# Rotated q by SBUF transfers, and v projected in column tiles, in a fused attention and FFN block

**Profile.** How to read it: one execution, slowest core, us unless ns; L and a number is a source line. 1 busy time by engine, 2 the same in 40 slices (tenths; PEclk the granted TensorE clock), 3 DMA queues, 4 the chain that set the end, 5 groups by cost and what they waited for, 6 DMA issues and landing times.

```text
span 1031.5 us, 16932 instructions
## 1 busy us (share of the span) xinstructions
PE 998.0 (97%) x5705; PEld 385.9 (37%) x5705; DVE 863.2 (84%) x1232; ACT 700.6 (68%) x1371; POOL 604.2 (59%) x907
## 2 busy tenths in 40 slices
PE   3899999999999999999999999999999999999997
PEld 2333334343433434333343433434343343434334
DVE  7889988989988797988979798897888879788861
ACT  1176776767777676767767677676767767677783
POOL 5647384574837647484664738557483764746253
PEclk9689999999999999999999999999999999999998
DMA  5420101112011110201111011111201112020000
GB/s 175 146 60 22 54 23 56 45 29 71 9 55 45 44 58 18 74 14 57 47 41 57 22 55 32 56 46 28 71 14 50 45 45 58 18 77 7 14 13 33
DMA packets 38697, 48.59 MB, mean 47 GB/s; under 512 B 18385, under 2 KB 25298, under 8 KB 38610
## 3 DMA queue, kind: packets, MB, share of 16 engines
q1 hardware_dynamic: 38274, 46.63, 15.0%
q10 hardware_dynamic: 336, 0.87, 0.2%
HBM read 33.59 MB, written 12.58 MB: 45 GB/s over the span
## 4 chain that ended last, share of the span: by engine, by line
PE 88%; DVE 6%; ACT 3%; issue 1%; DMA 1%; POOL 1%; POOLq 0%; SPq 0%; DVEq 0%
PE cps L587 23%; PE scT L575 21%; PE sc L562 19%; PE misc L529 7%; PE misc L551 4%; DVE negm L821 3%; PE misc L537 2%; ACT probs L690 2%; PE misc L501 2%; PE misc L516 2%; PE misc L542 2%; PE misc L503 1%; PE misc L495 1%; PE misc L490 1%; ACT xnT L665 1%
## 5 line engine op out<-in xcount | busy, mean ns | idle before, releaser
L821 DVE TENSOR_REDUCE negm<-sc 128x2 f32<-128x1024 f32 x512 | 608.0, 1214 | 113.9 <-PE sc L562 110.8
L690 ACT ACTIVATE probs<-scT 128x512 f32<-128x512 f32 x996 | 541.4, 595 | 216.2 <-PE scT L575 211.4
L575 PE MATMUL scT<-Q,K 75*128 75x512 bf16 x996 | 382.1, 384 | 3.7 <-ACT probs L690 2.5
L562 PE MATMUL sc<-K,Q 72*128 72x512 bf16 x1024 | 354.0, 387 | 6.9 <-DVE negm L821 4.1
L587 PE MATMUL cps<-probs,V 128*32 128x512 f32 x2048 | 273.3, 606 | 0.5 <-ACT probs L690 0.5
L575 PEld LDWEIGHTS scT<-Q,K 75*128 75x128 bf16 x996 | 97.8, 98 | 260.3 <-ACT probs L690 192.1
L562 PEld LDWEIGHTS sc<-K,Q 72*128 72x128 bf16 x1024 | 100.8, 99 | 94.1 <-DVE negm L821 21.8
L1032 POOL TENSOR_TENSOR hh<-hh,hmag 128x704 f32<-128x704 f32 x32 | 53.8, 1680 | 108.3 <-DVE hmag L776 108.3
L1043 POOL TENSOR_TENSOR hh<-gt,up 128x352 f32<-128x352 f32 x64 | 58.9, 929 | 65.0 <-DVE gt L851 54.0
L587 PEld LDWEIGHTS cps<-probs,V 128*32 128x32 f32 x2048 | 40.3, 108 | 91.0 <-ACT probs L690 56.4
L997 POOL TENSOR_SCALAR mp<-negm 128x16 bf16<-128x16 f32 x64 | 14.9, 233 | 101.0 <-DVE negm L821 100.3
(11 more groups left out here) (123 smaller groups left out, 1024.2 us busy)
## 6 DMA issues: line engine op xcount, KB each, us to landing
Q<-q_scr SPq DMA_DIRECT2D x64, 288.0 KB
q_scr<-qp SPq DMA_DIRECT2D x64, 96.0 KB, 1.9
K<-k_scr SPq DMA_DIRECT2D x90, 48.0 KB
x_all<-x SPq DMA_DIRECT2D x16, 256.0 KB, 6.2
rep<-d_scr SPq DMA_DIRECT2D x16, 256.0 KB, 3.3
out<-ob SPq DMA_DIRECT2D x16, 256.0 KB, 2.0
k_scr<-kp SPq DMA_DIRECT2D x48, 32.0 KB
Q<-mrow SPq DMA_DIRECT2D x64, 12.0 KB
```

Of the source, the lines that this page charges most:

```text
L562: nc.tensor.matmul(sc[:, q % NS, :], Q[0:KC, par, h, t * P:t * P + P], K[0:KC, par, h // GH, :], start=True, stop=True).then_inc(s_sc, 1)
L575: nc.tensor.matmul(transposed(b, e), K[0:KM, par, g, c * P:c * P + P], Q[0:KM, par, GH * g + j, :], start=True, stop=True).then_inc(s_scT, 1)
L690: nc.scalar.activation(probs[:, e % NP, :], transposed(b, e), ACT.Exp, scale=SCALE).then_inc(s_exp, 1)
L821: nc.vector.tensor_reduce(negm[:, g, col:col + 2], sc[:, q % NS:q % NS + 2, :], AX.X, ALU.max, negate=True).then_inc(s_max, 1)
```

**Timings so far.**

| | before |
|---|---|
| time, median of 3 runs | 1032.02 us (1031.75 to 1033.77) |
| profiled execution: its own time | 1033.36 us |
| its span | 1031.5 us |
| TensorE matmul busy | 998.0 us (97%) |
| TensorE weight loads | 385.9 us (37%) |
| VectorE busy | 863.2 us (84%) |
| ScalarE busy | 700.6 us (68%) |
| GpSimd busy | 604.2 us (59%) |
| chain that ended last | TensorE 88%, VectorE 6%, ScalarE 3% |
| mean granted TensorE clock | 0.985 of full speed |

**Computes.**

```python
xn = layernorm(x)
q = (xn @ Wq.T + bq).reshape(b, t, 16, 8)      # k, v: 4 heads of 8
q = q * cos + rotate_half(q) * sin             # rotate_half: [-x[1::2], x[::2]]
k = k * cos + rotate_half(k) * sin
probs = softmax(q @ k.T / sqrt(8))             # per head, 512 x 512
attn = (probs @ v) @ Wo.T + bo
ffn = fp4_linear(silu(fp4_linear(xn, w_gate)) * fp4_linear(xn, w_up), w_down)
out = x + attn + ffn
```

**Change tried.** The rotated q of every batch but the first is no longer projected. The rows of q are laid out by element of the head first, in an order (`PLACES`) in which the rotation is a move of whole groups of 16 partitions; four SBUF-to-SBUF transfers make `qs` from `qc`. VectorE now only adds the bias, and GpSimd multiplies by cosine and sine before it adds. The parts of q are stored by part instead of by head group, as soon as each is ready. v is projected in the k unit, in column tiles into columns 256 to 383 of the bank; VectorE adds its bias into `vT`, and the unit `v` is one transpose of `vT`, which VectorE copies out. The v weights are loaded from ScalarE's queue.

```diff
-FIRST_UNITS = {13: ("xnT", 2, 0), 15: ("k", 2, 0), 19: ("q", 2, 0), 21: ("qrot", 2, 0),
-               25: ("v", 2, 0), 29: ("mT", 1, 0)}
+FIRST_UNITS = {13: ("xnT", 2, 0), 15: ("k", 2, 0), 19: ("q", 2, 0), 23: ("v", 2, 0), 29: ("mT", 1, 0)}
+PLACES = [0, 1, 3, 7, 6, 4, 2, 5]
...
-        on = STAGE[kind] in st
+        on = STAGE[kind] in st and (kind != "qrot" or i == -2)
...
-            def store_q(b, g):
-                sp.wait_ge(s_qp, 3 * b + 3)
-                sp.dma_start(q_scr[g, :, :, :].rearrange("j r s -> r j s"),
-                             qp[32 * g:32 * g + 32, :, :]).then_inc(s_qw[g], 16)
+            def rotate_q(b):
+                sp.wait_ge(taken["q"], b + 1)
+                for to, fro, n in ((0, 16, 80), (80, 0, 16), (96, 112, 16), (112, 96, 16)):
+                    sp.dma_start(qs[to:to + n, :], qc[fro:fro + n, :]).then_inc(s_qrot, 16)
+
+            def store_q(b):
+                for g in range(KV):
+                    gate(sp, s_q[g], 16 * b)
+                for j in range(3):
+                    sp.wait_ge(s_qp, 3 * b + j + 1)
+                    sp.dma_start(q_scr[j, :, :], qp[:, j, :]).then_inc(s_qw[j], 16)
...
             def load_q(b, par, g):
-                sp.wait_ge(s_qw[g], 16 * (b + 1))
+                for j in range(3):
+                    sp.wait_ge(s_qw[j], 16 * (b + 1))
...
                     load_q(i + 1, 1 - par, 3)
+                if "A" in st:
+                    rotate_q(i + 2)
                 if "C" in st:
                     load_max(i, par, 2)
...
                 if kind == "k":
                     pe.wait_ge(taken["xnT"], b + 1)
                     if b == 0:
-                        pe.wait_ge(s_wk, 16 * 3)
+                        pe.wait_ge(s_wk, 16 * 5)
...
+                    for t in range(TT):
+                        last = nc.tensor.matmul(bank(kind, b)[32 * t:32 * t + 32, 2 * P:3 * P], wv[:, :],
+                                                xnT[:, t * P:t * P + P], start=True, stop=True,
+                                                tile_position=(0, 32 * t))
                     return last
                 if kind == "v":
-                    for t in range(TT):
-                        last = nc.tensor.matmul(bank(kind, b)[:, 32 * t:32 * t + 32], xnT[:, t * P:t * P + P],
-                                                wv[:, :], start=True, stop=True)
-                    return last
+                    pe.wait_ge(taken["k"], b + 1)
+                    return nc.tensor.transpose(bank(kind, b)[:, 0:P], vT[:, :], ident[:, :])
...
+                    else:
+                        nc.vector.tensor_scalar(qc[:, :], misc[:, :], bqs[:, 0:1], 1.0,
+                                                ALU.add, ALU.mult).then_inc(taken[kind], 1)
...
+                    last = nc.vector.tensor_scalar(vT[:, :], bank(kind, b)[:, 2 * P:3 * P], bv[:, 0:1], 1.0,
+                                                   ALU.add, ALU.mult)
                     last.then_inc(taken[kind], 1)
                 elif kind == "v":
                     gate(dve, s_vp, b)
-                    nc.vector.tensor_tensor(vstage[:, :, :],
-                                            bank(kind, b)[:, 0:TT * 32].rearrange("p (t n) -> p t n", t=TT),
-                                            bv[:, :, :], ALU.add).then_inc(taken[kind], 1)
+                    nc.vector.tensor_copy(vstage[:, :, :].rearrange("p t n -> p (t n)"),
+                                          bank(kind, b)[:, 0:P]).then_inc(taken[kind], 1)
...
             def split_q(b):
-                pool.wait_ge(taken["qrot"], b + 1)
+                pool.wait_ge(s_qrot, 4 * 16 * b)
+                nc.gpsimd.tensor_tensor(qc[:, :], qc[:, :], rq[:, 0, :], ALU.mult).then_inc(s_qturn, 1)
+                nc.gpsimd.tensor_tensor(qs[:, :], qs[:, :], rq[:, 1, :], ALU.mult).then_inc(s_qturn, 1)
+                pool.wait_ge(s_qturn, 2 * b)
                 nc.gpsimd.tensor_tensor(qs[:, :], qc[:, :], qs[:, :], ALU.add).then_inc(s_qadd0, 1)
```

More of the change, by code:

```diff
@@ L126, in before, with block_kernel @@
     return ("mT", i, 0) if i < NB else ("out", i - 2, 0)
-def block_kernel(nc, x, wqT, wqrT, wkkT, wvT, woT, bq2, bk2, bv_rows, bo_row, ctx_rows, w_ffn,
+def block_kernel(nc, x, wqT, wqrT, wkkT, wvT, woT, bq2, bk2, bv4, bo_row, ctx_rows, w_ffn,
                  rope_q, rope_k, eye, q_scr, k_scr, d_scr, out):
@@ L159, in block_kernel @@
         bks = sb("bks", [P, 2])
-        bv = sb("bv", [P, TT, 32])
+        bv = sb("bv", [P, 1])
         rq = sb("rq", [P, 2, S])
@@ L176, in block_kernel @@
         kp = sb("kp", [P, 3, P], BF16)
+        vT = sb("vT", [P, P])
         vstage = sb("vstage", [P, TT, 32])
@@ L254, in block_kernel @@
         s_mp = sem("m_parts_ready")
-        s_qw = [sem(f"q_parts_stored{g}") for g in range(KV)]
+        s_qrot = sem("q_rotated")
+        s_qturn = sem("q_turned")
+        s_qw = [sem(f"q_parts_stored{j}") for j in range(3)]
         s_kw = sem("k_parts_stored")
@@ L366, in _ @@
                 sp.dma_start(dst[:], src).then_inc(s_wk, 16)
-            for dst, src in ((wq, wqT), (wqr, wqrT), (bqs, bq2), (rq, rope_q), (wv, wvT), (bv, bv_rows)):
+            for dst, src in ((wq, wqT), (wqr, wqrT), (bqs, bq2), (rq, rope_q)):
                 sp.dma_start(dst[:], src).then_inc(s_w, 16)
@@ L394, in load_q @@
             def load_q(b, par, g):
-                sp.wait_ge(s_qw[g], 16 * (b + 1))
+                for j in range(3):
+                    sp.wait_ge(s_qw[j], 16 * (b + 1))
                 gate(sp, s_scT, TILES * (b - 2) + 16 * (g + 1))
                 sp.dma_start(Q[0:KC, par, GH * g:GH * g + GH, :],
-                             repeated(q_scr, g * 3 * 32 * S, 24, GH * S, GH * S, 3)).then_inc(s_q[g], 16)
+                             repeated(q_scr, g * GH * S, 24, H * S, GH * S, 3)).then_inc(s_q[g], 16)
             def body(i, par, st):
@@ L404, in body @@
                         store_k(0, j)
-                    for g in range(KV):
-                        store_q(0, g)
+                    store_q(0)
                     for g in range(KV):
@@ L414, in body @@
                         store_k(1, j)
+                    rotate_q(1)
                     load_max(0, 0, 0)
-                    for g in range(KV):
-                        sp.wait_ge(s_q[g], 16)
-                        store_q(1, g)
+                    store_q(1)
                     return
@@ L452, in body @@
                 if "A" in st:
-                    for g in range(KV):
-                        gate(sp, s_q[g], 16 * (i + 2))
-                        store_q(i + 2, g)
+                    store_q(i + 2)
                 if "O" in st:
@@ L499, in unit @@
                     if b == 0:
-                        pe.wait_ge(s_w, 16 * 6)
+                        pe.wait_ge(s_w, 16 * 4)
                     return nc.tensor.matmul(misc[:, :], wq[:, :], xnT[:, :], start=True, stop=True)
@@ L629, in _ @@
             nc.scalar.activation(warm[:, :], eps[:, :], ACT.Sqrt, bias=eps[:, 0:1])
+            for dst, src in ((wv, wvT), (bv, bv4)):
+                act.dma_start(dst[:], src).then_inc(s_wk, 16)
             act.dma_start(wf[:], w_ffn).then_inc(s_wf, 16)
@@ L830, in take @@
                     gate(dve, s_qp, 3 * b)
-                    nc.vector.scalar_tensor_tensor(qc[:, :], misc[:, :], bqs[:, 0:1], rq[:, 0, :],
-                                                   ALU.add, ALU.mult).then_inc(taken[kind], 1)
+                    if b == 0:
+                        nc.vector.scalar_tensor_tensor(qc[:, :], misc[:, :], bqs[:, 0:1], rq[:, 0, :],
+                                                       ALU.add, ALU.mult).then_inc(taken[kind], 1)
+                    else:
+                        nc.vector.tensor_scalar(qc[:, :], misc[:, :], bqs[:, 0:1], 1.0,
+                                                ALU.add, ALU.mult).then_inc(taken[kind], 1)
                 elif kind == "qrot":
@@ L837, in take @@
                     gate(dve, s_kadd, b)
+                    gate(dve, ready["v"], b)
                     for a in range(2):
@@ L941, in body @@
                         weight_scales()
-                        dve.wait_ge(s_wk, 16 * 3)
+                        dve.wait_ge(s_wk, 16 * 5)
                     if "S" in st and n in us and us[n][0] == "k":
                         weight_magic()
-                        dve.wait_ge(s_w, 16 * 6)
+                        dve.wait_ge(s_w, 16 * 4)
                     if "S" in st and n in us and us[n][0] == "q":
@@ L1012, in split_q @@
             def split_q(b):
-                pool.wait_ge(taken["qrot"], b + 1)
+                pool.wait_ge(s_qrot, 4 * 16 * b)
+                nc.gpsimd.tensor_tensor(qc[:, :], qc[:, :], rq[:, 0, :], ALU.mult).then_inc(s_qturn, 1)
+                nc.gpsimd.tensor_tensor(qs[:, :], qs[:, :], rq[:, 1, :], ALU.mult).then_inc(s_qturn, 1)
+                pool.wait_ge(s_qturn, 2 * b)
```

(17 more changed lines are left out.)

**After the run.** The kernel now needs 1.2% less time.

The changed kernel takes 1019.97 us (median of 4 runs, 1019.65 to 1021.25) beside 1031.9 us for the kernel before in the same comparison; the ratio is 0.9878, 95% interval 0.9866 to 0.989. That is 11.9 us less, where 22 us less was forecast, and 2 us above the forecast range of 1003 to 1018 us. The profiled execution after the change took 1019.65 us with a span of 1017.9 us. The profiled execution of before, at 1033.36 us, was 1.5 us above its median, so the two spans lie 13.6 us apart.

A forecast was written before the change was run, and what follows sets the result against it. TensorE, busy 97% of the span, was taken to bound the kernel; 0.87 + 0.89 us saved less 0.22 us gives 1.54 us per batch, over 14 batches 21.6 us, hence 1010 us, range 1003 to 1018.

The forecast's parts named there:

- The rotated projection: Pair with the rotated-q projection, steady part: left with a gate matmul alone, it falls from 4.43 to about 3.54 us, saving 0.89.
- plain pair: Pair of slots in the steady part with one gate or up matmul and one single transpose: 3.54 us.
- The v half: Pair holding the v projection: left with up plus one transpose, it falls from 4.41 to about 3.54 us, saving 0.87.
- The 0.22 us: Added cost in the k unit, which grows from 16 to 24 recorded column-tile matmuls: about 0.22 us per batch.
- until another engine becomes the limit: Steady part: a unit that disappears shortens its pair directly, up to the point where an engine other than TensorE limits.
- VectorE loses a wide operation and gains a narrow one: VectorE, counted as off the path: one 512-wide operation goes and a narrow one comes; no time given.
- The fill: Batch 1, projected there, may add about 1 us; extra v-weight wait and longer GpSimd chain may lose as much.
- Off the path: GpSimd's two added multiplies, 2.5 us per batch, fit its 4.46 us idle time; the four rotating transfers have ample time.
- The stall of 2.5 us per batch: Transfers or GpSimd delay the next batch's transposed maxima; TensorE stalls in 14 batches, ending near 1045 us; slower: chance 0.04.

**Why the prediction was wrong by half of the gain.**

Forecast: 1010 us, within 1003 to 1018, by 1.54 us saved in each of 14 passes. Measured: 1019.97 us, by 1.03 us in a steady pass. The direction was right, and the gain came out at about half.

- **The rotated projection was sized rightly.** The forecast was that taking its unit out shortens its pair from 4.43 us to that of a plain pair, 0.89 us. With the rotated q by transfers and v as before, that pair took 3.47 us and a steady pass 60.20 us in place of 61.15: 0.95 us.
- **The v half was the wrong term.** It was to bring 0.87 us in its own pair and cost 0.22 us in the k unit, 0.65 us net. The 0.22 us came as forecast. But with v back in its old form and the rest of the change kept, a steady pass was only 0.08 us longer, so in the whole change the v half brings 0.08 us: its pair fell from 4.42 to 4.02 us and not to 3.54, and the gate pair behind it took 3.58 us instead of 3.47, so 0.40 - 0.11 - 0.22 us. The whole kernel became 2.5 us slower with v back, 2.0 us of it in the fill; forecast were 9 us. The v half without the rotated half was not run.
- **The main cause of the shortfall: VectorE reads the transposed v out of the one shared bank too late, and TensorE waits for it.** After the change the weight load of the gate matmul behind v waits 7.8 us in 15 waits for this read-out, 0.52 us in a steady pass. The matmuls lose about 0.4 us by it: the gate matmul starts 0.30 us late, and its pair takes 0.11 us longer. VectorE is busy with no gap above 0.12 us from the q read-out to the v read-out, 8.97 us before and 9.08 us after the change; before, the gate matmul started 0.56 us behind the end of that run, so TensorE could gain no more than 0.56 us there, and did gain 0.39. With v read out ahead of two exponent operations on VectorE, nothing else changed, a pass fell from 60.12 to 59.74 us and the kernel took 1016.12 us; with ScalarE reading v out, 59.73 us and 1015.03 us. In both the wait was gone, and 0.38 to 0.39 of the missing 1.54 - 1.03 = 0.51 us came back. A second bank for v was not tried.
- **What stayed is in the same pair: 3.73 us with the bank out of the way, where 3.54 was forecast.** About 0.09 us of it is the transpose of v itself, in float32, where the plain pair's is in bfloat16: moved into slot 17, where the pair shows no wait for VectorE, it made a pair of 3.63 us. The rest is VectorE again, by its row maxima: with no unit but its up matmul in it the pair still took 3.72 us, where such bare pairs elsewhere take 3.47, and the rows show its scores waiting for VectorE to free their banks. No run changed the row maxima, so this last part is read from rows alone.
- **The step that failed** is the one that took a plain pair of another part of the pass, 3.54 us, as the length that the v pair would fall to, "until another engine becomes the limit", without looking whether one would. VectorE was the limit there, and the pair fell to 4.02 us. That VectorE loses a wide operation and gains a narrow one is true of the sum, but the lost one stood in slot 17, behind the busy run, and the gained one in slot 9, ahead of it. VectorE's 84% on the page is a mean over the span; in these slots it was busy nearly all the time.
- The Trainium skill warns of this in "TensorEngine Tiling (Array Packing)", section "PSUM Bottleneck": tiling speeds up TensorE but not the read-out of PSUM, and both ScalarE and VectorE should be used for it. The traces agree: the v half, forecast at 0.65 us a pass by TensorE's work alone, brought 0.08 us, and ScalarE as the reader brought 0.39 us per pass.
- **A smaller miss:** not all 14 passes are alike. Pass 0 saved only 0.19 us. Its v and rotated-q pairs fell as in the others, but its first pair, from the gate matmul to the up matmul, took 5.32 us after the change and 4.65 us before: TensorE's granted clock was 0.50 from 50 to 58 us in both traces, and from 58 to 60 us 0.71 after the change and 0.97 before. Pass 3, in which VectorE also computes the late deviations, saved 0.55 us: there the wait for the v read-out was 0.76 us and the v pair took 4.59 us. That is 1.3 us less than 14 equal passes; with 0.51 us missing in each of 14 it makes up the 8.5 us between the forecast 21.6 and the measured 13.1 us (the 15th copy of `xqT` came 856.43 us after the first before the change, 843.34 us after it). The fill gave 0.5 us. The medians lie 11.9 us apart and the two traces 13.6; where the traced execution of the kernel before lost its 1.5 us over the median is not shown.
- **Off the path, as forecast:** with the four transfers and both multiplies left out, a pass took 60.12 us and the kernel 1020.62 us, no change. The stall of 2.5 us per batch that was named as the way to a slower kernel did not come, though GpSimd's 4.46 us of idle time ahead of its second rounding was used up.

**What to carry to other kernels.**

Before a removed matmul is credited in full, look at the engine that reads out the next results in the same stretch: how long has it run without an idle time in its timeline, and how far behind the end of that run does the matmul that needs the bank start? That distance (0.56 us here, of which 0.39 us was gained) bounds the gain as long as the run does not get shorter, whatever the engine's share of the span says. When the bound is met, moving the read-out ahead of work that nobody waits for, or to an engine with idle time there, gives most of the lost gain back: here 4 to 5 us of 1020.

**What the hardware showed beyond that.**

VectorE's product of the gate path (`gt`, two SBUF inputs) became slower with no change to it: 625 ns in the mean before, 723 after, 814 with ScalarE reading v out. After the change, one of them on VectorE's timeline and the GpSimd operation that ran beside it:

```profile
507.93 1.02 DVE L870 SCALAR_TENSOR_TENSOR gt<-th,gs 128x352 f32<-128x352 f32 x1
```

```profile
507.18 1.39 POOL L1058 TENSOR_TENSOR hh<-hh,hst 128x704 f32<-128x704 f32 x1
```

It ended 0.38 us after the GpSimd multiply did (508.95 and 508.57). In the kernel before, the same product started at 515.31, after that multiply (513.21 + 1.38 = 514.59), and took 0.51 us. With ScalarE reading v out, it started at 504.80, took 1.46 us and ended 0.39 us after its multiply (504.48 + 1.39 = 505.87). So in these rows the earlier VectorE gets to it, the longer it takes, and it ends at the same distance from GpSimd's end. The Trainium skill has a rule for this in "SBUF — State Buffer", section "Who interferes with whom": a VectorE instruction with two SBUF inputs contends with a GpSimd instruction that reads SBUF, for ports that they share under an exclusive lock. The traces agree, but for 0.13 us: the product ends 0.38 us after GpSimd and takes 0.51 us alone. These products grew by 6.2 us in all (40.0 to 46.2 us), and without that VectorE's busy time would have fallen with its wide read-out gone (863.2 and 863.8 us).

TensorE's clock fell earlier in the fill after the change: from 25 to 35 us it had a granted clock of 0.50, the 1.2 GHz level, where the kernel before had 0.96 and fell to 0.50 only from 35 us on. What set it off is not shown: from 12 to 25 us, where the clock had a mean of 0.74 after the change and 1.00 before it, TensorE worked 5.01 and 5.06 us. With v projected as before and the rest of the change kept, the clock was 1.00 through the whole fill (to 55 us). In pass 0 the slower clock went with a first pair 0.67 us longer; in the time of whole executions nothing of it shows. Of the four executions with v read out early, the one with a mean granted clock of 0.996 took 1016.25 us, the three with 0.975 to 0.978 took 1015.73 to 1016.69 us. The first `xqT` copy came at 51.99 us at the slow clock and at 53.95 us with v as before at the full one, but these two kernels differ in more than the clock.
